# A transformer layer with 15 routed experts: half of the shared expert moved between the experts, six experts' weights rounded in DRAM

### Which function is being tuned?

```python
x = x + attn(layernorm(x))           # token mix, k/v/r products, WKV scan, W_output
h = layernorm(x)
probs = softmax(h @ router_w + router_bias)             # 16 routes
top_w, top_i = top_k(probs, 2); norm_w = top_w / (sum(top_w) + 1e-6)
routed = combine[:, 15:16] * h                          # route 15 is the identity
for e in range(15):                                     # I = 512
    routed += combine[:, e:e+1] * (silu(h @ gate_w[e]) * (h @ up_w[e]) @ down_w[e])
shared = silu(conv3(h)) * (h @ shared_up_w) @ shared_down_w
return x + shared + routed
```

### What was edited?

The plan holds shared quarters 0 and 1 ahead of the experts; the eight gate/up pairs of quarters 2 and 3 stand one behind each of experts 0 to 7, and the shared down products 4 to 15 stand in experts 0, 4, 5, 8 and 9. Output product, second norm and routing of the last chunk come earlier in the plan, and the row table is loaded at an entry of its own (`idx`). GpSimd's queue casts experts 3, 5, 7, 9, 11 and 13 from float32 to bfloat16 in DRAM, 12 of the 18 pieces during attention and 6 in the shared units; SyncE's queue loads these as bfloat16. Expert 0 is loaded at unit 24 of attention. The expert buffers are given by the list `BUF`: two serve experts 0 to 9, and buffers 2 and 3 lie over the shared expert's weights. Layout offsets move accordingly.

```diff
+BUF = [0, 1, 0, 1, 0, 1, 0, 1, 0, 1, 2, 0, 3, 1, 2]
+CASTED = (3, 5, 7, 9, 11, 13)
+CAST_UNITS = [n for n in range(6, 24) if n % 3 != 2]
...
+    out = [("ln2", 11), ("g", s(0, 0)), ("wo", 12), ("T2", 11), ("u", s(0, 0)),
+           ("wo", 13), ("ln2", 12), ("lg", 2), ("g", s(0, 1)), ("ln2", 13), ("T2", 12), ("u", s(0, 1)),
+           ("rk", 2), ("wo", 14), ("T2", 13), ("g", s(0, 2)), ("ln2", 14), ("wo", 15), ("u", s(0, 2)),
+           ("ln2", 15), ("T2", 14), ("g", s(0, 3)), ("T2", 15), ("u", s(0, 3)), ("lg", 3),
+           ("g", s(1, 0)), ("rk", 3), ("u", s(1, 0)), ("sd", 0),
+           ("g", s(1, 1)), ("sd", 1), ("u", s(1, 1)), ("sd", 2), ("idx", 0),
+           ("g", s(1, 2)), ("sd", 3), ("u", s(1, 2)), ("g", s(1, 3)), ("u", s(1, 3)), ("T", 0)]
     for e in range(NE):
         for ic in range(ICC):
             out += [("g", (("E", e), ic)), ("u", (("E", e), ic))]
             if e == 0:
-                out.append(("sd", 12 + ic))
+                out.append(("sd", 4 + ic))
+            if ic == 1 and e in (4, 5):
+                out += [("sd", 2 * e), ("sd", 2 * e + 1)]
+            if ic == 1 and e in (8, 9):
+                out += [("sd", 2 * e - 4), ("sd", 2 * e - 3)]
+        if e < 8:
+            out += [("g", s(2 + e // 4, e % 4)), ("u", s(2 + e // 4, e % 4))]
         if e + 1 < NE:
             out.append(("T", e + 1))
         out.append(("dn", e))
...
+    wb_d = dram("wb_d", [len(CASTED), 128, 3 * 4096], BF16, "Internal")
...
-    w_off = [o_a + 24576, o_m1, o_m0, o_a]
+    w_off = [o_m0, o_m1, o_a, o_a + 24576]
...
+        def w_free(eng, e, p):
+            f = max([f for f in range(e) if BUF[f] == BUF[e]], default=None)
+            if f is None:
+                if BUF[e] < 2:
+                    eng.wait_ge(s_pe, MS("t:r23" if BUF[e] == 0 else "t:r31"))
+                else:
+                    eng.wait_ge(s_pe, MS(f"t:u{gn[(('S', S_LAST), ICC - 1)]}"))
+                    if BUF[e] == 3:
+                        eng.wait_ge(s_pe, MS("t:sd15"))
+            elif p < 2:
+                eng.wait_ge(s_pe, MS(f"t:u{gn[(('E', f), 2 * p + 1)]}"))
+            else:
+                eng.wait_ge(s_pe, MS(f"t:d{ytile(f, NTT - 1)}_1"))
...
+            def to_bf16(m):
+                k, p = pieces[m]
+                g_.dma_start(wb_d[k][:, 4096 * p:4096 * (p + 1)], ew_d[CASTED[k]][:, 4096 * p:4096 * (p + 1)]
+                             ).then_inc(s_wb[k], 16)
...
+                if n in CAST_UNITS:
+                    to_bf16(m)
+                    m += 1
                 if n == 24:
-                    g_.wait_ge(s_pe, MS("t:r23"))
-                    for ic in range(ICC):
-                        g_.dma_start(cwS[ic][:].rearrange("p k o -> p (k o)"), cw_d[ic]).then_inc(s_cw[ic], 16)
-                if n == 27:
-                    g_.wait_ge(s_pe, MS("t:r26"))
+                    for p in range(3):
+                        expert_w(0, p)
+                if 25 <= n <= 28:
+                    g_.wait_ge(s_pe, MS(f"t:r{n - 1}"))
+                    g_.dma_start(cwS[n - 25][:].rearrange("p k o -> p (k o)"), cw_d[n - 25]).then_inc(s_cw[n - 25], 16)
+                if n == 30:
+                    g_.wait_ge(s_pe, MS("t:r29"))
                     g_.dma_start(suS[:].rearrange("p i k o -> p (i k o)"), su_d[:]).then_inc(s_su, 16)
...
+                elif what == "u" and a[0][0] == "S" and m < len(pieces):
+                    g_.wait_ge(s_pe, MS(f"t:u{gn[a]}"))
+                    to_bf16(m)
+                    m += 1
...
+            def expert_w(e, p):
+                if e not in CASTED:
+                    return
+                sy.wait_ge(s_wb[CASTED.index(e)], 16 * 3)
+                w_free(sy, e, p)
+                sy.dma_start(wt[BUF[e]][:, 4096 * p:4096 * (p + 1)],
+                             wb_d[CASTED.index(e)][:, 4096 * p:4096 * (p + 1)]).then_inc(s_eb[BUF[e]][p], 16)
```

More of the change, by code:

```diff
@@ L171, in build_one @@
     assert pos[0] <= 212863, pos[0]
-    w_off = [o_a + 24576, o_m1, o_m0, o_a]
+    w_off = [o_m0, o_m1, o_a, o_a + 24576]
     wt = [place(f"wt{j}", [128, 3 * 4096], BF16, w_off[j])[0] for j in range(NW)]
-    cwS = [place(f"cwS{ic}", [128, 24, 128], BF16, o_m0 + 6144 * ic)[0] for ic in range(ICC)]
-    suS, _ = place("suS", [128, ICC, CC, 128], BF16, o_a)
-    sdS, _ = place("sdS", [128, ICC, C], BF16, o_a + 8192)
+    cwS = [place(f"cwS{ic}", [128, 24, 128], BF16, o_a + 6144 * ic)[0] for ic in range(ICC)]
+    suS, _ = place("suS", [128, ICC, CC, 128], BF16, o_a + 24576)
+    sdS, _ = place("sdS", [128, ICC, C], BF16, o_a + 24576 + 8192)
     xg = [place(f"xg{j}", [128, NTT, C], BF16, o_b + 6144 * j)[0] for j in range(2)]
@@ L217, in w_gu @@
     def w_gu(e, ic, j):
-        return wt[e % NW][:, (2 * ic + j) * C:(2 * ic + j + 1) * C].rearrange("p (k o) -> p k o", k=CC)
+        return wt[BUF[e]][:, (2 * ic + j) * C:(2 * ic + j + 1) * C].rearrange("p (k o) -> p k o", k=CC)
     def w_dn(e):
-        return wt[e % NW][:, 8192:12288].rearrange("p (k o) -> p k o", k=ICC)
+        return wt[BUF[e]][:, 8192:12288].rearrange("p (k o) -> p k o", k=ICC)
     plan = stages()
@@ L244, in build_one @@
         s_su, s_sd = sem("s_su"), sem("s_sd")
+        s_wb = [sem(f"s_wb{i}") for i in range(len(CASTED))]
         s_ew = [[sem(f"s_ew{j}_{p}") for p in range(3)] for j in range(NW)]
+        s_eb = [[sem(f"s_eb{j}_{p}") for p in range(3)] for j in range(NW)]
         s_ls = [sem(f"s_ls{i}") for i in range(2)]
@@ L258, in w_here, with w_next @@
         def w_here(eng, e, p):
-            eng.wait_ge(s_ew[e % NW][p], 16 * (e // NW + 1))
+            nth = len([f for f in range(e + 1) if BUF[f] == BUF[e] and (f in CASTED) == (e in CASTED)])
+            eng.wait_ge((s_eb if e in CASTED else s_ew)[BUF[e]][p], 16 * nth)
+        def w_free(eng, e, p):
[11 more added lines that the diff above has]
+                eng.wait_ge(s_pe, MS(f"t:d{ytile(f, NTT - 1)}_1"))
+        def w_next(what, a):
+            if what == "u" and a == (("S", S_LAST), ICC - 1):
+                return [(BUF.index(2), p) for p in range(3)]
+            if what == "sd" and a == NT - 1:
+                return [(BUF.index(3), p) for p in range(3)]
+            if what == "u" and a[0][0] == "E" and a[1] % 2 == 1:
+                e, p = a[0][1], a[1] // 2
+            elif what == "dn":
+                e, p = a, 2
+            else:
+                return []
+            return [(f, p) for f in range(e + 1, NE) if BUF[f] == BUF[e]][0:1]
         def acc_no(what, a):
@@ L283, in acc_all, with acc_rows @@
                     eng.wait_ge(s_acc[r], 16 * k)
+        def acc_rows(eng, n):
+            acc_all(eng, max([m + 1 for m in range(n) if acc_order[m][0] == "dn"], default=0))
         main = ExitStack()
@@ L411, in up, with bank_read @@
                 PE(mm, f"u{n}")
+            def bank_read(h, what, a):
+                before, b = acc_order[acc_no(what, a) - 1]
+                if before == "sd":
+                    t.wait_ge(s_dv, MS(f"v:so{b}"))
+                elif h == 0:
+                    t.wait_ge(s_sc, MS(f"s:y{b}"))
+                else:
+                    t.wait_ge(s_dv, MS(f"v:yo{b}"))
             def shared_down(g):
@@ L418, in shared_down @@
                 else:
-                    t.wait_ge(s_dv, MS(f"v:so{g - 1}"))
+                    for h in range(2):
+                        bank_read(h, "sd", g)
                 t.wait_ge(s_dv, MS(f"v:h{gn[(('S', c), ICC - 1)]}"))
@@ L448, in down @@
                     for h in range(2):
[L449 to L454, removed]
+                        bank_read(h, "dn", q)
                         for kc in range(ICC):
@@ L741, in _ @@
                 elif what == "sd":
-                    if a == 4:
-                        v.wait_ge(s_tab, 16)
-                        DV(v.tensor_copy(idxS[:], tabS[:, :, 0]), "idx")
                     shared_out(a)
+                elif what == "idx":
+                    v.wait_ge(s_tab, 16)
+                    DV(v.tensor_copy(idxS[:], tabS[:, :, 0]), "idx")
                 elif what == "T":
@@ L942, in _ @@
         def _(g_):
+            pieces = [(k, p) for k in range(len(CASTED)) for p in range(3)]
+            def to_bf16(m):
+                k, p = pieces[m]
+                g_.dma_start(wb_d[k][:, 4096 * p:4096 * (p + 1)], ew_d[CASTED[k]][:, 4096 * p:4096 * (p + 1)]
+                             ).then_inc(s_wb[k], 16)
             def carry(n):
@@ L958, in table @@
                                               tks[:, g, k, :], None).then_inc(s_tb, 16)
[L960 to L973, removed]
+            def expert_w(e, p):
+                if e in CASTED:
+                    return
+                w_free(g_, e, p)
+                g_.dma_start(wt[BUF[e]][:, 4096 * p:4096 * (p + 1)], ew_d[e][:, 4096 * p:4096 * (p + 1)]
+                             ).then_inc(s_ew[BUF[e]][p], 16)
             def rows_in(e):
@@ L993, in shared_add @@
                         g_.wait_ge(s_x1s[i], 16 * 8)
```

(40 more changed lines are left out.)

### Where does the old version spend its time?

One profiled execution on the slowest core, in us unless ns is written; L12 is line 12 of the kernel. 1 busy time (PEld: TensorE's weight loads), 2 busy tenths in 40 slices (PEclk: granted clock), 3 DMA queues, 4 the chain that ended last, 5 costly groups with the idle time before them and its releaser, 6 DMA issues.

```text
span 986.1 us, 11883 instructions; the slowest of 8 cores (969.7 to 986.1 us)
## 1 busy us (share of the span) xinstructions
PE 701.0 (71%) x3727; PEld 351.0 (36%) x3784; DVE 407.1 (41%) x701; ACT 327.1 (33%) x584; POOL 208.3 (21%) x258
## 2 busy tenths in 40 slices
PE   1676597779789779896899597567755567546580
PEld 1232243334334334342344354334432334324340
DVE  5889788768977743032212222112111111102120
ACT  5362566685543564661001022111211112111120
POOL 1000000000050041103301150333322233213131
PEclk9999898988778789999899889788777787768895
DMA  7876132120419999874834999999999999999663
GB/s 178 160 150 105 45 106 85 60 93 23 150 57 206 215 194 210 176 173 64 179 72 85 182 169 173 181 168 171 181 172 184 176 174 179 179 171 171 122 99 65
DMA packets 34323, 140.58 MB, mean 143 GB/s; under 512 B 5856, under 2 KB 5984, under 8 KB 27344
## 3 DMA queue, kind: packets, MB, share of 16 engines
q0 software_dynamic: 20896, 98.87, 60.0%
q1 hardware_dynamic: 10624, 33.45, 11.0%
q10 hardware_dynamic: 2736, 7.44, 2.0%
HBM read 156.13 MB, written 44.61 MB: 204 GB/s over the span
## 4 chain that ended last, share of the span: by engine, by line
DMA 33%; PE 24%; DVE 18%; issue 11%; ACT 7%; POOL 4%; ACTq 0%; DVEq 0%; SPq 0%; POOLq 0%
DMA xg<-ln_d,idxS 25%; PE ps L379 5%; PE ps L305 5%; DMA out<-ysb,idxS 4%; PE ps L456 3%; DVE DN L567 3%; DVE PQ L559 3%; DVE mix L536 2%; PE ps L337 2%; DVE mix L532 2%; PE ps L423 2%; DMA x1r<-x 2%; PE ps L406 2%; DMA l2r<-ln_d 2%; DVE PQ L557 2%
## 5 line engine op out<-in xcount | busy, mean ns | idle before, releaser
L305 PE MATMUL ps<-mix,wqkv 128*128 128x512 bf16 x746 | 196.6, 420 | 45.7 <-DVE mix L536 23.3
L305 PEld LDWEIGHTS ps<-mix,wqkv 128*128 128x128 bf16 x768 | 78.4, 105 | 154.6 <-issue 115.7
L440 PE MATMUL ps<-tri_sb,xg 128*128 128x128 bf16 (+1 forms) x360 | 33.9, 270 | 130.8 <-DMA xg<-ln_d,idxS 122.6
L1004 POOL DMA_INDIRECT out<-ysb,idxS x45 | 69.4, 1542 | 265.9 <-issue 101.9
L456 PE MATMUL ps<-wt,hE 128*128 128x512 bf16 (+1 forms) x345 | 104.2, 451 | 8.1 <-issue 4.5
L855 ACT ACTIVATE sg<-ps 128x320 f32<-128x320 f32 (+1 forms) x76 | 35.8, 471 | 199.2 <-PE ps L389 100.6
L337 PE MATMUL ps<-wo_sb,yT 128*128 128x512 bf16 x254 | 71.5, 436 | 20.5 <-DVE x1r L576 20.4
L440 PEld LDWEIGHTS ps<-tri_sb,xg 128*128 128x128 bf16 (+1 forms) x360 | 29.0, 129 | 138.6 <-issue 138.3
L862 ACT ACTIVATE xgT<-ps 128x1024 bf16<-128x1024 bf16 (+1 forms) x23 | 20.1, 875 | 166.3 <-PE ps L440 166.3
L389 PE MATMUL ps<-xgT,wt 128*128 128x320 bf16 x480 | 75.1, 299 | 0.0
L409 PE MATMUL ps<-xgT,wt 128*128 128x320 bf16 x480 | 75.0, 299 | 0.0
(11 more groups left out here) (127 smaller groups left out, 932.9 us busy)
## 6 DMA issues: line engine op xcount, KB each, us to landing
wt<-ew POOLq DMA_DIRECT2D x45, 1024.0 KB, 30.5
x1r<-x SPq DMA_DIRECT2D x18, 512.0 KB, 6.5
out<-x1r SPq DMA_DIRECT2D x16, 512.0 KB
out<-ysb POOLq DMA_DIRECT2D x16, 512.0 KB
xr<-x SPq DMA_DIRECT2D x14, 512.0 KB, 4.5
wqkv<-wqkv POOLq DMA_DIRECT2D x8, 768.0 KB, 10.2
ln_d<-ln2tok ACTq DMA_DIRECT2D x16, 256.0 KB, 5.4
l2r<-ln_d SPq DMA_DIRECT2D x16, 256.0 KB, 4.4
```

Source lines behind the costliest of these rows:

```text
L305: mm = t.matmul(ps[:, bank, :], wqkv[:, d, b, kc, :], mix[s % 2][:, b, kc, :], start=(kc == 0), stop=(kc == CC - 1))
L440: mm = t.transpose(pt[q % 2][:, kc, 0:w], xg[e % 2][0:w, j, 128 * kc:128 * (kc + 1)], EYE[0:w, 0:w])
L1004: g_.indirect_dma_start(out_d[:], bass.IndirectOffsetOnAxis(ap=idxS[0:w, q:q + 1], axis=0), ysb[n % NY][0:w, :], None, compute_op=OP.add). ...
```

### How long did it take before?

| | us |
|---|---|
| median of 3 runs (lowest to highest) | 995.1 (994.3 to 998.77) |
| the profiled execution | 987.57 |
| its span (slowest core) | 986.1 |
| TensorE busy | 701.0 (71%) |
| VectorE busy | 407.1 (41%) |
| ScalarE busy | 327.1 (33%) |
| GpSimd busy | 208.3 (21%) |

### Faster or slower?

Change in run time: -3.8%.

The changed kernel takes 958.11 us (955.59 to 960.01) against 996.26 us (994.3 to 998.77) for the kernel before: ratio 0.9617, 95% interval 0.9587 to 0.9646. That is 38 us where 85 were forecast, and 3 us above the forecast's range. In some executions the cores of one die run at a lower clock than the others and the time is longer; the ratios leave these out.

A forecast was written before the change was run, and what follows sets the result against it. Two limits in turn: DMA engines mostly idle in attention, full in the routed experts while TensorE waits. 50 us earlier plus 46 us less transfer gives 96, less some 11, leaves 85 us: 910 us predicted, 870 to 955.

The forecast's parts named there:

- the forecast's second term: Routed experts' stretch: 46 us less transfer, from savings of 52 and 19 us with about 25 us back.
- its first and larger one: Ahead of the routed experts: eight shared gate/up pairs, 55 us, move into TensorE's waits; experts start about 50 us earlier.
- start 50 us earlier plus 46 us less transfer gives 96 us: Whole kernel: earlier experts' start and less DMA time in their stretch add to 96 us, before some 11 us off.
- Eighteen cheaper loads, 52 us: Routed stretch: eighteen 1 MB pieces come by the hardware queue at 3.4 instead of 6.3 us, saving 52 us.
- Expert 0 in attention, 19 us: Routed stretch: loading expert 0 during attention saves 19 us of DMA time.
- Eight output adds, 25 us back: Routed stretch: eight shared output adds of 0.5 MB move in and give about 25 us back.
- Twelve casts in idle time: Attention: twelve casts, 75 us of DMA time, fall where the DMA engines are idle.
- the stall at attention's end: Attention's end, first shared units: expert 0's load and casts queue ahead of other loads; about 1010 us, slower 0.05.

### Why the direction was right and the size wrong

**The main cause of the gain** is the casting of four experts' weights during attention, not the moved shared units. Those 12 casts alone, on the old plan, brought ratio 0.9596 (951.5 us, where the kernel before took 988.6 us), the same as the whole change (958.1 us, 0.9617) within the intervals. They shortened the experts' stretch (from the first transposes of expert 0's rows to the end) from 445 to 406 us and left its start within 4 us (535.0 and 531.4 us). The new plan without casts brought 0.9932, and 0.9899 with expert 0's load put back behind attention. A rival is that taking loads off GpSimd's queue lets the gathers through sooner; then DMA idle time should have fallen. It did not: behind attention's last product (length times DMA share, slowest core) DMA busy time went from 550 to 502 us with those 12 casts, and idle time stayed at 82 us. So the direction came out right by the forecast's second term, the cheaper loads, and hardly by its first and larger one, the earlier start.

**The step that failed** was the sum "start 50 us earlier plus 46 us less transfer gives 96 us". In the changed kernel the experts start 18 us earlier (513.4 instead of 531.4 us) and their stretch is 15 us shorter (430.1 instead of 445.4). The first term was true of the plan by itself, but worth little as time. With the plan alone (no casts, expert 0 loaded behind attention) the experts did start 50 us earlier (481.8 instead of 531.4 us), and their stretch grew by 46 us (491.2 instead of 445.4); the kernel took 983.6 us, ratio 0.9899. The forecast itself had said that the DMA engines are full there and that TensorE waits for them. In a stretch whose length is the transfer time, work laid into TensorE's waits frees TensorE, not the DMA engines; an earlier start counts only for the DMA idle time that it removes. Counted so, the plan alone took DMA idle time behind attention from 82 to 59 us, while DMA time went from 550 to 567 us, because every weight piece still had to come: by the DMA records of the slowest cores the 8 KB packets, which are the weight loads, took 316 instead of 301 us there, one more 1 MB load of the shared expert among them, and adds and gathers took 199 instead of 200 us. The rival, that output adds waiting behind weights hold the end up, fell: with expert 10's load moved out of their way the wait in experts 8 and 9 shrank by 15 us, came back in experts 10 and 11, and the kernel took 954.7 us.

**Eighteen cheaper loads, 52 us**: right. By the trace's DMA records on the slowest cores, weight transfers in the experts' stretch went from 259.5 to 145.5 + 60.9 us of DMA time, 53 us less; with the loads kept and 15 of the casts left out the kernel was 50 us faster than without any casting (938.2 and 988.6 us); only one expert's copy was made there, and all six experts loaded it.

**Expert 0 in attention, 19 us**: wrong. Its three pieces stood ahead of the experts' stretch before, too: 39 pieces of weights fall into the stretch in both kernels. Loading it late cost the changed kernel 6 us (963.7 us). Without casts the early load took 21 us of DMA time from behind attention (546 instead of 567 us), but idle time grew from 59 to 73 us and attention by 6 us, and the kernel took 988.6 instead of 983.6 us, with intervals that overlap.

**Eight output adds, 25 us back**: right in size for the stretch, though the adds lay behind attention before, too. The 4 KB packets of the casting queue, which are the adds and the gathers, grew from 153.7 to 175.3 us of DMA time in the stretch. With 6 us for rows of the identity route, which came into the stretch too, the stretch's DMA time went from 419.0 to 394.3 us: 25 us less where 46 were forecast.

**Twelve casts in idle time, and six that the sum left out**: the forecast gave the twelve no cost and did not price the six behind attention. It put the twelve at 75 us of DMA time; by their packets they took 107 us in the changed kernel and 88 on the old plan. They cost attention some 5 us on the old plan (359.1, and 360.2 with eighteen casts, instead of 354.0 us). The six cost more than they saved on the old plan, where they turned a gain into nothing: ratio 0.9596 with twelve casts, 1.0044 with eighteen, the start at 591 instead of 535 us. On the new plan they probably did too: without them the changed kernel's ratio is 0.9483 (939.7 us) instead of 0.9617, with intervals that just touch, and its experts start at 485.0 instead of 513.4 us. On the old plan with eighteen casts a 0.5 MB store, a 0.5 MB load and a 0.25 MB load stood in the chain of work that ended last with 30.13, 21.24 and 26.35 us; in the kernel before, loads of 0.5 MB landed in 6.5 us (median) and the one at this place of the chain in 11.83 us. On the new plan the load of `x`, the row table's load and the first gather took 17.36, 18.85 and 11.11 us in the chain with the six casts, 8.79, 5.70 and 3.37 without them: 29 us more in all, as much as the start comes later on these cores. The Trainium skill's page "DMA: Bandwidth & Descriptors", section "Issuing engines are not separate DMA queues", says that transfers started by SyncE, ScalarE and GpSimd run on the same 16 DMA engines and interleave. By that rule casts on GpSimd's queue can hold up loads on SyncE's, and the waits in these chains agree. The forecast had named this danger, the stall at attention's end, as its way to a slower kernel; it came true in part and was paid by a larger gain. Not all of the stall is the casts': the waits for 0.5 MB stores at attention's end were 19.05 and 24.12 us in the changed kernel and 20.01 and 24.97 us in it without any cast.

What stays open: why the same six casts delay the start by 56 us on the old plan and by 28 us on the new one (the new plan has fewer shared outputs there, and other loads stand in the queue; neither was tried), and why the early load of expert 0 pays 6 us with casts and nothing without.

### What carries over to other kernels?

Where the DMA share stands near 1, write the stretch as DMA busy time plus DMA idle time and ask of each edit which of the two it lowers; filling the waits of another engine is worth only the DMA idle time that goes with it (here 82 to 59 us), however large they look in the profile. Move transfers into a stage whose DMA engines are idle and whose chain has few short transfers, and stop there: six more casts put where the chain waits for stores and loads cost more than they saved on the old plan, and probably on the new one. When two parts of a change are to add up, try each alone, for here one part gave the gain, one gave little and one took some back.

### What did the runs show of the hardware?

A 1 MB piece of weights cost, by the mean time of its 8 KB packets in the DMA records: 832 ns each when cast from DRAM into the on-chip buffers (before, experts' stretch), 423 ns when loaded as bfloat16 by the hardware queue, and 1112 ns when cast from DRAM to DRAM during attention in the changed kernel (918 ns in the old plan with twelve casts, 943 ns in the new plan with twelve). With 128 packets on 16 engines that is 6.7, 3.4 and 8.9 (7.3, 7.5) us of DMA time. A cast in DRAM with its later load thus took 1.6 to 1.8 times the DMA time of the direct casting load; here it paid only by where it was done.
